# A graph network's node step: the low part of the edge weights in row-tiled products, y turned in the first layer's banks

### What does this kernel compute?

```python
agg_edge = segment_sum(edge_attr, dst, num_segments=100000)      # 100000 x 48
collected = concatenate([x, agg_edge], axis=1)                   # 100000 x 176
h = silu(collected @ W1 + b1)                                    # 176 -> 256
h = silu(h @ W2 + b2)                                            # 256 -> 256
delta_u = h @ W3 + b3                                            # 256 -> 128
x_ = x + delta_u
return layernorm(x + x_, eps=1e-5)                               # rows of 128, no scale or shift
```

### Which lines change?

- The edge products. `aggT` has 128 rows per group: 64 rows with the high part of the 48 sums and again the high part of sums 32 to 47, and 64 rows with the rest of the 48 sums and ones (for the bias). One product per half, against `w1e[:, d]`, covers hi x hi, lo x hi, the bias, and hi x lo of rows 32 to 47. What is left, the high part of rows 0 to 31 with the low part of the weights, is done for two groups and both halves by four products of 32 rows each, `layer_1_rest`, each in its own quarter of the PE rows and its own PSUM bank, once in two steps. Two of the four read rows that a DMA copied to another quarter (`agg_rest`, SP, two copies per pair of groups).
- Layer 1 has four banks, two per parity of the group. y is turned into one of them (`y_ps`), after the Silu has read it. Layer 2, layer 3 and the turned sums have banks 4 to 7. The filler products (`keep_awake`) are gone.
- The sums of two groups are turned one step sooner, in the even step, and ACT rounds both groups' 64 rows in that step. The table rows are loaded by two DMAs per group (the second repeats columns 32 to 47).
- In the setup, POOL prepares the combined weights; raw weights lie in buffers that are used later.

```diff
-        aggT = sb("aggT", [AGG_ROWS, 2, GROUP], F32R)
+        aggT = sb("aggT", [128, 3, GROUP], F32R)
+        agg_rest = sb("agg_rest", [128, GROUP], F32R)
...
-        l1_both = ctx.enter_context(nc.psum_tensor("l1_both", [128, HALVES, 512], F32))
-        bank = [l1_both[:, 0, :], l1_both[:, 1, :]]
-        bank += [ctx.enter_context(nc.psum_tensor(f"bank{i}", [128, 512], F32)) for i in range(2, 8)]
-        l1_ps, l2_ps = bank[0:2], bank[2:4]
-        l3_ps, yT_ps, aggT_ps = bank[4], bank[5], bank[6]
+        l1_both = [ctx.enter_context(nc.psum_tensor(f"l1_both{d}", [128, HALVES, 512], F32)) for d in range(2)]
+        bank = [l1_both[k // 2][:, k % 2, :] for k in range(4)]
+        bank += [ctx.enter_context(nc.psum_tensor(f"bank{i}", [128, 512], F32)) for i in range(4, 8)]
+        l1_ps, l2_ps = (bank[0:2], bank[2:4]), bank[4:6]
+        l3_ps, aggT_ps = bank[6], bank[7]
+        y_ps = (bank[0], bank[2])
...
@@ sync
+            def copy_rest(s):
+                if s.has(2):
+                    sp.wait_ge(agg_hi_ready, s.done(3))
+                    if s.has(0):
+                        sp.wait_ge(rest_done, s.pairs(0))
+                    for d in range(2):
+                        at = edge_rows_of(d)[0]
+                        sp.dma_start(agg_rest[at + TILE_ROWS:at + 2 * TILE_ROWS, :].bitcast(F32),
+                                     aggT[at:at + TILE_ROWS, s.agg_slot(2 + d), :].bitcast(F32)).then_inc(rest_copied, 16)
...
-                    sp.dma_start(agg_in[:, s.slot(4, AGG_RING) // 2, :, at:at + EDGE_DIM],
-                                 table[bass.ds(s.first_node(4), GROUP), :]
-                                 .rearrange("(p j) c -> p j c", j=NODES_J))\
-                        .then_inc(agg_landed[s.slot(4, AGG_RING)], 16)
+                    rows = table[bass.ds(s.first_node(4), GROUP), :].rearrange("(p j) c -> p j c", j=NODES_J)
+                    to = agg_in[0:NODES_P, s.slot(4, AGG_RING) // 2, :, at:at + TURN_ROWS]
+                    sp.dma_start(to[:, :, 0:EDGE_DIM], rows).then_inc(agg_landed[s.slot(4, AGG_RING)], 16)
+                    sp.dma_start(to[:, :, EDGE_DIM:], rows[:, :, TILE_ROWS:]).then_inc(agg_landed[s.slot(4, AGG_RING)], 16)
...
@@ tensor
             def layer_1_edges(s, m):
                 d = s.off % 2
-                cols = slice(m * 128, (m + 1) * 128)
-                o = l1_ps[m][:, 0:GROUP]
-                nc.tensor.matmul(o, w1e_hi[:, cols], aggT[:, d, :], start=False, stop=False)
-                nc.tensor.matmul(o, w1e_lo[:, cols], aggT[:, d, :], start=False, stop=True).then_inc(l1_done, 1)
+                nc.tensor.matmul(l1_ps[d][m][:, 0:GROUP], w1e[:, d, m * 128:(m + 1) * 128], aggT[:, s.agg_slot(0), :],
+                                 start=False, stop=True).then_inc(l1_done, 1)
+
+            def layer_1_rest(s):
+                pe.wait_ge(rest_copied, s.landed(0, 2, per=32))
+                for d in range(2):
+                    for m in range(HALVES):
+                        k = 2 * d + m
+                        rows = slice(k * TILE_ROWS, (k + 1) * TILE_ROWS)
+                        moving = aggT[rows, s.agg_slot(d), :] if m == 0 else agg_rest[rows, :]
+                        last = nc.tensor.matmul(l1_ps[d][m][:, 0:GROUP], w1e_rest[rows, m * 128:(m + 1) * 128], moving,
+                                                start=(d == 1), stop=False)
+                last.then_inc(rest_done, 1)
...
@@ turn_y
                     pe.wait_ge(yT_ready, s.done(-3))
-                    if at is None and s.has(-4):
-                        pe.wait_ge(y_rows_ready, s.done(-4))
+                    if s.has(0):
+                        pe.wait_ge(h1_ready, s.done(0))
+                    elif at is None:
+                        pe.wait_ge(y_rows_ready, s.done(-5))
...
@@ step of PE
-                    if s.has(-1):
-                        pe.wait_ge(h1_ready, s.done(-1))
...
-                        for m in range(HALVES):
+                    if even:
+                        if s.has(-1):
+                            pe.wait_ge(h1_ready, s.done(-1))
+                        if s.has(-5):
+                            pe.wait_ge(y_rows_ready, s.done(-5))
+                        for m in range(HALVES):
                             layer_1_nodes(s, m)
-                            if m == 0:
-                                pe.wait_ge(aggT_ready, s.done(0))
-                            layer_1_edges(s, m)
-                if s.has(1) and s.slot(1, 2) == 0:
+                        if s.has(2) and not first:
+                            turn_sums(s)
+                        if s.has(-4):
+                            pe.wait_ge(y_rows_ready, s.done(-4))
+                        layer_1_rest(s)
+                    for m in range(HALVES):
+                        if not even:
+                            layer_1_nodes(s, m)
+                        if m == 0:
+                            pe.wait_ge(aggT_ready, s.done(0))
+                        layer_1_edges(s, m)
...
                 layer_3(s)
                 layer_2(s)
                 turn_y(s)
...
@@ scalar, after the Silu of the even step
+                    for d in range(2):
+                        at = edge_rows_of(d)[0]
+                        nc.scalar.activation(aggT[at:at + TURN_ROWS, s.agg_slot(2 + d), :],
+                                             aggT_ps[at:at + TURN_ROWS, 0:GROUP], ACT.Copy).then_inc(agg_hi_ready, 1)
```

More of the change, by code:

```diff
@@ L47 @@
 TURN_ROWS = 64
-AGG_ROWS = TURN_ROWS + EDGE_DIM
-LOW, HIGH = slice(0, EDGE_DIM), slice(TURN_ROWS, AGG_ROWS)
+TILE_ROWS = 32
+TWICE = EDGE_DIM - TILE_ROWS
+assert EDGE_DIM + TWICE == TURN_ROWS
 RING = 8
@@ L110, in slot, with agg_slot, landed @@
         return (self.off + k) % ring
-    def landed(self, k, ring=RING):
-        return self.ring_no * (16 * RING // ring) + 16 * ((self.off + k) // ring + 1)
+    def agg_slot(self, k):
+        return 0 if (self.off + k) % 2 == 0 else 1 + (self.off + k) // 2 % 2
+    def landed(self, k, ring=RING, per=16):
+        return self.ring_no * (per * RING // ring) + per * ((self.off + k) // ring + 1)
     def group(self, k):
@@ L205, in build_gnn @@
         x_flat = x_in[:].rearrange("p g n -> p (g n)")
+        out_flat = out_rows[:].rearrange("p g j c -> p (g j c)")
+        raw_at = [zero_cols + zero_cols % 2]
+        for n in (HID, HALVES * HID):
+            raw_at.append(raw_at[-1] + n)
+        w1x_raw = within(out_flat, raw_at[0], 128, (HID,))
+        w2_raw = within(out_flat, raw_at[1], 128, (HALVES, HID))
+        w3_raw = within(out_flat, raw_at[2], 128, (HALVES, NODE_DIM))
+        w1e_raw = within(agg_in[:].rearrange("p a j c -> p (a j c)"), 0, 128, (3, HID))
         reach = within(y_flat, 2 * CHUNK * EDGE_TILE, chunks, (CHUNK, groups))
@@ L299, in node_steps, with edge_rows_of @@
                 step(s)
+        def edge_rows_of(d):
+            return (d * TURN_ROWS, TURN_ROWS - d * TURN_ROWS)
         def last_rows(k):
@@ L328, in _ @@
                 load_edges(c, c)
[L329 to L335, removed]
+            for dst, src in ((w1x_raw, W1[0:NODE_DIM, :]),
+                             (w1e_raw, edge_W1),
+                             (w2_raw, W2.rearrange("(t p) n -> p t n", p=128)),
+                             (w3_raw, W3.rearrange("(t p) n -> p t n", p=128)),
                              (b2_col[:], b2), (b3_col[:], b3)):
@@ L370, in step @@
                         .then_inc(x_landed[s.slot(3)], 16)
+                if not s.in_loop and s.group(0) == -2:
+                    copy_rest(s)
                 if s.has(4):
@@ L390, in step @@
                         .then_inc(out_stored[s.slot(-LAG, OUT_RING)], 16)
+                if s.off % 2 == 0 and s.has(0):
+                    copy_rest(s)
             node_steps(sp, step)
@@ L575, in spread_next @@
                     spread_half(c + 2, b, n)
[L577 to L581, removed]
             def sum_chunk(c, b):
@@ L632, in _, with turn_sums @@
                     sum_chunk(4 * i + k, k % 2)
+            def turn_sums(s):
+                for k in (2, 3):
+                    pe.wait_ge(agg_landed[s.slot(k, AGG_RING)], s.landed(k, AGG_RING, per=32))
+                if s.has(1):
+                    pe.wait_ge(aggT_ready, s.done(1))
+                for j in range(NODES_J):
+                    last = nc.tensor.transpose(
+                        aggT_ps[0:2 * TURN_ROWS, j * NODES_P:(j + 1) * NODES_P],
+                        agg_in[0:NODES_P, s.slot(2, AGG_RING) // 2, j, :], ident[0:NODES_P, 0:NODES_P])
+                last.then_inc(aggT_done, 1)
+            pe.wait_ge(dve_setup, NEEDS_READY)
+            turn_sums(Step(0, -2, groups))
             sum_chunk(chunks - 2, 0)
             sum_chunk(chunks - 1, 1)
-            pe.wait_ge(dve_setup, NEEDS_READY)
-            pe.wait_ge(weights_split, 10)
+            pe.wait_ge(weights_split, SPLITS)
             def layer_1_nodes(s, m):
@@ L641, in layer_1_nodes @@
```

(98 more changed lines are left out.)

62 lines of the change are left out of this document (28 added, 34 removed).

### What does the profiler show before the change?

One profiled execution on the slowest core, in us unless ns is written; L12 is line 12 of the kernel. 1 busy time (PEld: TensorE's weight loads), 2 busy tenths in 40 slices (PEclk: granted clock), 3 DMA queues, 4 the chain that ended last, 5 costly groups with the idle time before them and its releaser, 6 DMA issues.

```text
span 1536.9 us, 34086 instructions
## 1 busy us (share of the span) xinstructions
PE 1519.5 (99%) x7760; PEld 1292.3 (84%) x7760; DVE 1380.3 (90%) x3583; ACT 1334.9 (87%) x2162; POOL 937.3 (61%) x567
## 2 busy tenths in 40 slices
PE   8999999999999999999999999999999999999996
PEld 8998888888888888888888888888888888888885
DVE  6666899999999999999999999999999999899997
ACT  3337899999999999999999999999999999999997
POOL 5337788778878877887887888788777300000003
PEclk9999999999999999999999999999999999999999
DMA  9964355555555555555555555555545433333332
GB/s 302 334 187 83 57 96 98 93 101 93 99 94 100 93 97 94 102 94 97 94 100 93 100 93 101 93 99 93 101 92 100 88 92 82 90 84 91 83 84 81
DMA packets 339212, 163.16 MB, mean 106 GB/s; under 512 B 273410, under 2 KB 306400, under 8 KB 339180
## 3 DMA queue, kind: packets, MB, share of 16 engines
q1 hardware_dynamic: 172635, 152.02, 37.1%
q0 software_dynamic: 166400, 10.51, 13.5%
q10 hardware_dynamic: 145, 0.26, 0.0%
HBM read 81.66 MB, written 80.19 MB: 105 GB/s over the span
## 4 chain that ended last, share of the span: by engine, by line
PE 98%; DVE 1%; ACT 0%; DMA 0%; issue 0%; SPq 0%; DVEq 0%; ACTq 0%
PE bank L679 12%; PE bank L680 12%; PE bank L681 12%; PE l_both L651 6%; PE l_both L643 6%; PE l_both L652 6%; PE bank L664 6%; PE l_both L644 6%; PE bank L663 6%; PE l_both L645 6%; PE bank L665 6%; PE bank L692 6%; PE bank L592 5%; PE bank L726 3%; PE l_both L568 1%; PE bank L568 1%
## 5 line engine op out<-in xcount | busy, mean ns | idle before, releaser
L523 POOL DMA_INDIRECT node_sums<-sums_out,rows_out x400 | 843.2, 2108 | 218.5 <-issue 212.1
L1094 DVE TENSOR_TENSOR h_lo<-h,h_hi 128x500 fp32r<-128x500 f32 x400 | 270.0, 691 | 54.9 <-ACT h_hi L823 53.5
L680 PE MATMUL bank<-h_lo,w_hi 128*128 128x500 f32 x800 | 311.2, 389 | 0.0
L679 PE MATMUL bank<-h_hi,w_hi 128*128 128x500 f32 x800 | 311.2, 389 | 0.0
L681 PE MATMUL bank<-h_hi,w_lo 128*128 128x500 f32 x800 | 310.6, 388 | 0.0
L818 ACT ACTIVATE h<-bank,b_col 128x500 f32<-128x500 f32 x400 | 269.9, 675 | 39.0 <-PE bank L681 34.2
L1167 DVE TENSOR_TENSOR h_lo<-h,h_hi 128x1000 fp32r<-128x1000 f32 x200 | 240.9, 1205 | 27.3 <-ACT h_hi L864 22.7
L823 ACT ACTIVATE h_hi<-h 128x500 fp32r<-128x500 f32 x400 | 249.3, 623 | 17.9 <-ACT h L818 4.2
L855 ACT ACTIVATE h<-l_both 128x1000 f32<-128x1000 f32 x200 | 201.8, 1009 | 56.0 <-PE l_both L652 48.1
L864 ACT ACTIVATE h_hi<-h 128x1000 fp32r<-128x1000 f32 x200 | 207.2, 1036 | 2.5
L1138 DVE TENSOR_SCALAR out_rows<-y_rows,mean,rstd 125x128 f32<-125x128 f32 x573 | 200.7, 411 | 0.0
(11 more groups left out here) (126 smaller groups left out, 2870.6 us busy)
## 6 DMA issues: line engine op xcount, KB each, us to landing
x_in<-xT SPq DMA_DIRECT2D x200, 250.0 KB, 4.7
out<-out_rows SPq DMA_DIRECT2D x192, 250.0 KB
node_sums<-out_rows SPq DMA_DIRECT2D x30, 625.0 KB, 8.2
agg_in<-node_sums SPq DMA_DIRECT2D x200, 93.8 KB
edges<-edge_rows SPq DMA_DIRECT2D x50, 196.0 KB, 6.2
node_sums<-sums_out,rows_out POOLq DMA_INDIRECT x400, 4.4
out<-y_rows SPq DMA_DIRECT2D x7, 240.0 KB
yT<-target_rows SPq DMA_DIRECT2D x2, 195.3 KB
```

Of the source, the lines that this page charges most:

```text
L523: nc.gpsimd.indirect_dma_start(table, bass.IndirectOffsetOnAxis(ap=rows_out[:, b, u:u + 1], axis=0), sums_out[:, b, u, :], None, bounds_ch ...
L679: nc.tensor.matmul(o, w2_hi[:, t, cols], h1_hi[:, d, t, :], start=(t == 0), stop=False)
L680: nc.tensor.matmul(o, w2_hi[:, t, cols], h1_lo[:, d, t, :], start=False, stop=False)
L1094: nc.vector.tensor_tensor(h2_lo[:, d, m, :], h2[:, m, :], h2_hi[:, d, m, :].bitcast(F32), ALU.subtract).then_inc(h2_lo_ready, 1)
```

### What were the times without the change?

| | |
|---|---|
| median of 3 runs | 1541.38 us (1541.14 to 1541.69) |
| the profiled execution's own time | 1538.73 us |
| its span in the profile | 1536.9 us |
| granted PE clock | 0.998 of full |
| PE busy | 1519.5 us (99%) |
| PE weight loads | 1292.3 us (84%) |
| DVE busy | 1380.3 us (90%) |
| ACT busy | 1334.9 us (87%) |
| POOL busy | 937.3 us (61%) |
| chain that ended last | PE 98%, DVE 1% |
| DMA | 163.16 MB in 339,212 packets, mean 106 GB/s |

### What did the forecast say?

PE was taken to bound the kernel, at 98% of the chain of waits, until DVE binds. 1541.4 - 51 (edge products) - 1 (fillers) + 4 (new waits) = 1493 us, range 1476 to 1528.

### What happened to the run time?

Run time went up by 3.6%.

The kernel got slower. It takes 1598.3 us (median of four runs, 1588.9 to 1599.9) against 1541.5 us before, a ratio of 1.0356 (95% interval 1.0315 to 1.0396). The forecast was 1493 us.

The account below looks back on a forecast made before the run.

Parts of the forecast that it names:

- Smaller table loads and the two copies per pair are issued a step or more ahead: In SP's queue: the table loads and copies go out a step or more before use; no time was counted for them.
- The row-tiled products run side by side: On PE, layer 1's four 32-row products per pair would run in parallel, taking about one product, 0.23 us.
- They cost 0.39 us per pair: On PE, the four 32-row products: one product's time plus a disturbance on entering and one on leaving, 0.39 us, an estimate.
- two disturbances of 0.08 us: On PE, entering and leaving the row-tiled products: each delays as the y turn does, next product 0.31 us instead of 0.23.
- PE gets 0.51 us per pair: On PE, edge products per pair: 1.81 - 0.91 - 0.39 = 0.51 us saved, 51 us over 100 pairs.
- allowed only 4 us for it: DVE and ACT keep the same work with little idle time left at 96% of the old pace: some 4 us of new waits.
- The y turned in layer 1's banks: ACT's copy of y ends at 902.79 us, before PE would reach the row-tiled products at about 903.0 us.
- the margin was narrow: Between the end of ACT's copy of y, 902.79 us, and PE reaching the row-tiled products, about 903.0 us.
- Filler products out: On PE, removing the four filler products gives 1 us.
- The forecast's own way to the other side: On PE, four products in sequence, 0.23 us each, plus 0.1 us per pair: about 1551 us; slower overall given 0.09.

### Why was the prediction wrong?

The forecast was 1493 us, faster by 3%, and the kernel took 1598.3 us, slower by 3.6%. The main cause of the measured outcome is that the table rows (the edge sums, loaded for each group of nodes) reach PE too late. The change turns the sums one step sooner, and at the same time puts a second load of 500 packets of 64 bytes per group, and two copies per pair of groups, into the one queue that issues the loads. PE waits 41.8 us in all at the turn of the sums, where it never waited; the span grew by 58.5 us. Both ways out were measured. With the second load left out and all else as changed, the kernel took 1558 us, 0.95% above the kernel before. With all DMAs kept and the loads issued one step sooner, it took 1562 us, 1.5% above, of which one new wait of 10.8 us in the first steps is 0.7%. Either brings the pair of groups (two steps, from one turn of sums to the next) from 14.6 us to between 14.1 and 14.2 us while POOL's scatters run. It takes both, the short lead and the longer queue, to make most of the loss.

Point by point:

- **"Smaller table loads and the two copies per pair are issued a step or more ahead."** This is the step that failed. It was asserted, not worked out, and the sum has no term for it. Measured, the load of a pair's second group is issued 4.9 us ahead of its turn (mean of 500 to 1000 us), less than a step of 7.3 us, where it was 13.9 us before the change. The trace before had the first number, 13.8 us in the pair read there. Turning a step sooner takes some 7 us of that, the second load 1.1 us of issuing, the copies 1.3 us and up to 2.9 us; the load's own issue takes 0.9 us, and it needs another 3.3 to 4 us to land. In one pair read closely nothing was left, and PE stood idle for 1.7 us.
- **The queue's delays add to each other.** Putting the copies behind the table loads took them out of the way of the load, and still the kernel took 1601 us; with more lead for the loads as well it took 1621 us, with PE waiting 63.7 us for the copies. DMAs issued right behind the two loads stall: two copies take 2.3 to 2.5 us there in the mean while the scatters run (up to 3.5 us), against 1.6 us in the changed kernel's place behind the store. With the second load left out, the store takes 0.33 us to issue in the mean of 500 to 1000 us, against 0.70 us with it. That most of it depends on the scatters follows from the stretch after them, where the kernel with the copies behind the loads ran at 13.92 us per pair, without a wait of PE. Which resource fills up inside the DMA path was not isolated. The Trainium skill, "DMA: Bandwidth & Descriptors", Specifications, puts the least transfer for full line rate at 512 bytes. The packets of the second load have 64 bytes, and of the 110,000 packets that the change adds 94% are under 512 bytes; no run here shows at what rate they went.
- **The row-tiled products run side by side: right.** They start within 0.01 us of one another. The Trainium skill, "TensorEngine Tiling (Array Packing)", Key Properties, says the same of tiles, and by that rule the trace agrees.
- **They cost 0.39 us per pair: too low.** Leaving them out took 0.62 us off the stretch from the turn to layer 3 (0.89 against 1.51 us), and 0.54 and 0.69 us off two early pairs (13.14 against 13.68 us and 13.07 against 13.76 us). The forecast counted one product, 0.23 us, and two disturbances of 0.08 us. In fact the next product starts 0.43 us after the four, and the turn ahead of them takes 0.52 us to their start, where it takes 0.35 us to the next product without them. The Trainium skill, "TensorEngine Tiling (Array Packing)", Key Properties, says that a change of tiling mode drains TensorE; that fits, though no run here separates a drain from other causes. The Trainium skill, "TensorE: Matmul & The Clock Gate", Part 3, Measured speedup vs the span model, gives a factor of 3.07 for four row tiles of 512 columns; here four products cost 0.62 us instead of 0.91, a factor of 1.5.
- **PE gets 0.51 us per pair: it got 0.2, then 0.1.** While ACT and DVE were less busy, pairs without a wait took 13.76 us against 14.00. Later, with the output rows to scale, they took 13.86 to 13.88 us at best, since PE's weight loads waited for the rests of h from DVE (8.1 us in 300 us, in the kernel with the copies behind the loads), which waited for ACT. The forecast knew that DVE had 7% of slack but allowed only 4 us for it. ACT's two roundings in one step, after a Silu that waits for a longer layer 1, may have a share in it; no run separates that.
- **The first steps were not looked at.** They cost 13.8 us: PE waited 7.0 and 4.3 us at the turns of the second and the third pair, where SP had finished issuing the last load 3.1 and 3.7 us before, and ran at half clock for some us after each. With only the copies put behind the loads, the fourth turn came at 153.6 instead of 160.3 us, though the whole took 1601 us. Without the extra DMAs the turn near 210 us comes 7.5 us sooner than in the changed kernel (208.1 against 215.6 us).
- **The y turned in layer 1's banks: no loss.** The copy of y by ACT ended at 1492.71 us, the row-tiled products began at 1493.48 us, and PE has no wait for it in its list; once one of its weight loads waited 0.5 us. That the margin was narrow, as forecast, did not matter.
- **Filler products out: 1 us.** No run prices this term by itself.
- **The forecast's own way to the other side** was four products one after another, up to 1551 us. It did not happen, and the time lies 47 us above it: that way had nothing of the loads in it.

Added up against the profile: 13.8 us in the first steps, and over the other 98 pairs 44.7 us; 0.6 us for each of some 70 pairs during the scatters and 0.2 us for the rest would be some 47 us. What stays open is the part that neither fix removed: without any extra DMA the kernel still took 0.65% more than before, with pairs of 14.19 us during the scatters although 13.93 us after them. PE's waits there are for DVE's rests of h (6.2 us) and some table loads (7.3 us); what lengthens the chain of ACT and DVE while the scatters run was not tested. The traces show one thing that goes with it: DVE's own instructions take longer then. With the loads issued one step sooner, DVE was busy 13.07 us per pair during the scatters and 12.73 us after them, and its scaling of output rows took 397 ns against 341 ns. Before the change it was 435 against 341 ns, but PE needed 14.00 us per pair, and it did not show. How much of the 0.2 to 0.3 us per pair this makes is open.

### What carries over to other kernels?

Before moving a consumer a step sooner, measure for each of its inputs how long before its use the load was issued, and subtract all that the change puts ahead of it in the same queue: here 13.8 us had to pay for 7 us of step, 0.9 us of the load's own issue, 1.1 us of second load, 1.3 to 2.9 us of copies and 3.3 to 4 us of landing, which is 13.6 to 15.9 us. An idle queue before says nothing on this, since the kernel's steps form a ring, and any item in the ring counts each time round. And where PE is 99% busy with ACT and DVE at 92 to 93%, a product taken off PE is worth its full time only until the next engine's chain is met; here a quarter to a half of the counted gain arrived in the pairs in which no load was late.

### What did the runs show of the hardware?

- Four products of 32 rows and 500 columns, each in its own quarter of the rows and its own bank, start within 0.01 us, and PE goes on 0.43 us later; with the slower turn ahead of them it is 0.62 us, against 0.91 us for four in a row.
- A DMA of 32 rows to issue on SP took 0.63 us after the scatters (1.25 us for two), and up to 1.7 us behind two loads of 500 small packets each (3.3 us for two) while indirect scatters ran. A queue's issue time is no constant of the instruction.
- After a wait of 7.0 us on PE the turn took 1.07 us for four transposes instead of 0.59, and products came every 0.41 us instead of 0.23: the lower of the two clock levels, 1.2 instead of 2.4 GHz, for about 3 us (the granted clock from 133 to 137 us was 0.51). A long wait costs more than its own length.
- While POOL issued indirect scatters, DVE's scaling of 125 x 128 output values took 397 to 435 ns in the mean (up to 1.03 us), and 341 ns after them. In the kernel before the change DVE was busy 13.15 us per pair during the scatters and 12.77 us after them.
